# A graph kernel's node stage and last stage, done in groups of 512 nodes inside the two loops over edges

**Profiler page.** The page is one execution under the profiler, slowest core; times in us unless marked ns, Lnnn a source line. Parts: engine busy times, 40 slices in busy tenths (PEclk is TensorE's granted clock), DMA queues, the critical chain, the costliest instruction groups (busy, mean ns, idle before and its releaser), DMA issues. The chain is left out here.

```text
span 4282.5 us, 81315 instructions
## 1 busy us (share of the span) xinstructions
PE 3484.9 (81%) x24167; PEld 3252.2 (76%) x24167; DVE 2213.4 (52%) x5557; ACT 1715.3 (40%) x2766; POOL 3070.1 (72%) x3202
## 2 busy tenths in 40 slices
PE   6888777777777777778678888888888888888888
PEld 3877777777777777777557888888888888888885
DVE  3767777676767777777473333333333333333333
ACT  3655556555555555565352222222222222222223
POOL 4777777777777777777337777777777777777771
PEclk9999999999999999999785555555555555555557
DMA  5333333333333333333232222222222222222221
GB/s 165 80 72 75 73 74 73 73 75 73 75 72 75 73 75 73 74 73 74 66 92 60 58 57 57 58 57 57 58 57 57 58 57 57 57 58 57 57 57 45
DMA packets 398438, 292.81 MB, mean 68 GB/s; under 512 B 266467, under 2 KB 341755, under 8 KB 398300
## 3 DMA queue, kind: packets, MB, share of 16 engines
q0 software_dynamic: 100032, 205.87, 20.6%
q1 hardware_dynamic: 289948, 81.55, 8.4%
q10 hardware_dynamic: 8386, 4.57, 0.4%
HBM read 271.33 MB, written 20.32 MB: 68 GB/s over the span
## 5 line engine op out<-in xcount | busy, mean ns | idle before, releaser
L605 POOL DMA_INDIRECT he<-h_table,src_i x1563 | 1528.9, 978 | 488.4 <-issue 476.0
L1313 POOL DMA_INDIRECT msg<-p_table,src x1563 | 1478.3, 946 | 485.8 <-issue 476.3
L1345 PE MATMUL p_edge<-r_win,hotT 80*128 80x128 f32 x3136 | 735.7, 429 | 265.5 <-DVE msg L1430 265.2
L1430 DVE TENSOR_TENSOR msg<-msg,p_edge 128x512 f32<-128x512 f32 x392 | 252.0, 684 | 1301.3 <-DMA msg<-p_table,src 1301.1
L1345 PEld LDWEIGHTS p_edge<-r_win,hotT 80*128 80x128 f32 x3136 | 683.6, 330 | 300.7 <-issue 300.1
L1357 PE MATMUL p_sum<-hot,msg 128*128 128x80 f32 x3136 | 714.9, 423 | 0.8 <-DVE acc L1442 0.8
L1357 PEld LDWEIGHTS p_sum<-hot,msg 128*128 128x128 f32 x3136 | 693.1, 333 | 0.9 <-issue 0.9
L1392 ACT ACTIVATE msg<-msg 128x1024 f32<-128x1024 f32 x196 | 207.1, 1057 | 1016.6 <-DVE msg L1430 690.2
L650 PE MATMUL p_score<-qk_win,heT 128*128 128x80 f32 x3136 | 447.4, 265 | 0.0
L650 PEld LDWEIGHTS p_score<-qk_win,heT 128*128 128x128 f32 x3136 | 433.6, 192 | 0.0
L1386 ACT ACTIVATE hotT<-p_hot 80x512 f32<-80x512 bf16 x392 | 211.1, 588 | 532.4 <-PE p_hot L1333 532.4
(11 more groups left out here) (177 smaller groups left out, 4537.6 us busy)
## 6 DMA issues: line engine op xcount, KB each, us to landing
feat<-in_edge_attr_dram SPq DMA_DIRECT2D x196, 128.0 KB
he<-h_table,src_i POOLq DMA_INDIRECT x1563
msg<-p_table,src POOLq DMA_INDIRECT x1563
qk_win<-qk_table SPq DMA_DIRECT2D x196, 40.0 KB
qk_two<-qk_table SPq DMA_DIRECT2D x392, 20.0 KB
r_win<-r_table SPq DMA_DIRECT2D x196, 40.0 KB
qk_table<-qk SPq DMA_DIRECT2D x13, 512.0 KB, 3.2
h_table<-h_rows ACTq DMA_DIRECT2D x13, 258.0 KB, 4.1
```

Source lines behind the costliest of these rows:

```text
L605: e.indirect_dma_start(out=he[u][:, j, 0:ROW], out_offset=None, in_=h_table[:, :], in_offset=bass.IndirectOffsetOnAxis(ap=src_i[u][:, j:j ...
L1313: e.indirect_dma_start(out=msg[u][:, j, :], out_offset=None, in_=p_table[:, :], in_offset=bass.IndirectOffsetOnAxis(ap=src_i[u][:, j:j + 1 ...
L1345: mm = e.matmul(p_edge[h][:, j % 4, :], hotT[:, j * P:(j + 1) * P], r_win[u][:, :], start=True, stop=True)
L1430: e.tensor_tensor(part, part, p_edge[h][:, :, :], ALU.add).then_inc(both_done[h], 1)
```

**Old kernel.**

| what | value |
|---|---|
| profiled execution, its own time / its span | 4284.38 / 4282.5 us |
| PE / DVE / ACT / POOL busy, share of the span | 81% / 52% / 40% / 72% |
| POOL in the stretch 150 to 2040 us (layer 0), busy | 1441 of 1890 us |
| DVE / ACT / PE in that stretch, busy; granted clock | 1349 / 1110 / 1481 us; 0.99 |
| POOL in the stretch 2400 to 4180 us (layer 1), busy | 1346 of 1780 us |
| DVE / ACT / PE in that stretch, busy; granted clock | 586 / 380 / 1542 us; 0.50 |
| last stage, one group's PE work by its rows (three products, `wn2` product) | 26 x 0.67 us x 3 and 104 x 0.29 us for 13 groups |
| a table load of ACT (ACT_TABLE_LOAD) | 1283 ns |

**Computes.**

```python
# layer 0: attention over the edges of each destination
h = x @ Wx.T + bx
e = concat(edge_attr, cos(abs(node_vec[src] - edge_weight) * time_w + time_b)) @ We.T
alpha = softmax over each dst of sum(q[dst] * (k[src] + e)) / sqrt(128)
m = segment_sum((v[src] + e) * alpha, dst)
h = h + tanh(h @ A.T + m + b_ac)             # A = W_ac - W_ac.T - 0.1 I
x = layernorm(x + tanh(h))
# layer 1: an MLP on edges, a sum, an MLP on nodes
edge = relu(concat(x[src], x[dst]) @ We1 + be1) @ We2 + be2
agg = segment_sum(edge, dst)
mesh = relu(concat(x, agg) @ Wn1 + bn1) @ Wn2 + bn2
out = layernorm(x + x + mesh)
```

**Patch.** Layer 0's loop handles one group of 512 nodes in each of its last 14 turns, spread over the seven chunks; the group's first node comes from a list of 14 made at the start (`node_i`), read into a register, and is one whose sums are finished by then. A fifteenth group, at the fixed place N - 512, follows behind the last chunk. What it needs of x, hT, acc and h is moved by DMA into buffers that were free after the start of layer 0; x1 and its transpose go to DRAM (`x1_table`, `x1T_dram`) instead of staying in SBUF. Layer 1 clears `acc` on ScalarE at its start, and does the last stage in the same manner, again 14 groups in the last 14 turns and one behind. The two separate stages are gone; copies of them remain in a branch that is taken only where a chunk spans more than its window, which it did not before with this input.

Cut to its core:

```diff
             return c[0] * (16 * J) + r * (TURNS * 16 * J - skipped) + (16 * J - (skipped if is_last(c) else 0))
 
-        def chunks(e, run, apart_first=None):
+        def chunks(e, run, apart_first=None, grouped=None, ahead=0, begin=None):
+
 
             for u in range(SLOTS):
                 (apart_first or run)((0, u))
-            with e.Fori(1, TURNS - 1) as i:
+            before = FROM + ahead if grouped else TURNS - 1
+            with e.Fori(1, before) as i:
                 for u in range(SLOTS):
                     run((i, u))
+            if begin:
+                begin()
+            if grouped:
+                with e.Fori(0, TURNS - 1 - before) as k:
+                    for u in range(SLOTS):
+                        grouped((k + before, u), k)
             for u in range(SLOTS):
-                run((TURNS - 1, u))
+                if grouped:
+                    grouped((TURNS - 1, u), TURNS - 1 - before)
+                else:
+                    run((TURNS - 1, u))
...
+            def load_nodes(e, n, b):
+
+                e.wait_ge(x1_out, val(e, n * 16 + 16))
+                e.sem_inc(passed, 1)
+                e.dma_start(x_rows, x[bass.ds(b, G), :].rearrange("(b p) d -> p b d", p=P)).then_inc(node_in, 16)
+                if isinstance(b, int):
+                    e.sem_inc(node_in, 16)
+                else:
+                    e.dma_start(hT_g, hT[:, bass.ds(b, G)]).then_inc(node_in, 16)
+
+            def load_sums(e, n, b, chunks_in):
+                e.wait_ge(added, chunks_in)
+                if isinstance(b, int):
+                    e.sem_inc(acc_in, 32)
+                else:
+                    e.sem_inc(passed, 1)
+                    e.dma_start(acc_g[:, 0, :], acc[:, 0, bass.ds(b, G)]).then_inc(acc_in, 16)
+                    e.dma_start(acc_g[0:A2, 1, :], acc[0:A2, 1, bass.ds(b, G)]).then_inc(acc_in, 16)
...
+            def load_h(e, n, b):
+                e.wait_ge(anti_full, val(e, n + 1))
+                e.sem_inc(passed, 1)
+                e.dma_start(hn, h_table[bass.ds(b, G), 1:ROW].rearrange("(b p) d -> p b d", p=P)).then_inc(hn_in, 16)
...
+            def make_anti(e, n, b):
+                e.wait_ge(node_in, val(e, n * 32 + 32))
+                e.wait_ge(tab_done, val(e, n * 2 + 1))
+                part = hT[:, b:b + G] if isinstance(b, int) else hT_g
+                for k in range(GB):
+                    mm = e.matmul(p_node[:, k * D:(k + 1) * D], part[:, k * P:(k + 1) * P], aT[:, :], start=True, stop=True)
+                mm.then_inc(anti_full, 1)
+
+            def make_val(e, n, b, half):
+                if half == 0:
+                    e.wait_ge(anti_done, val(e, n + 1))
+                    e.wait_ge(acc_in, val(e, n * 32 + 32))
+                else:
+                    e.wait_ge(val_done, val(e, n * 2 + 1))
+                part = acc[:, :, b:b + G] if isinstance(b, int) else acc_g
+                for k in range(2):
+                    at = (2 * half + k) * P
+                    to = p_node[:, k * ROW:(k + 1) * ROW]
+                    e.matmul(to, part[0:A2, 1, at:at + P], we_bvT[:, :], start=True, stop=False)
+                    mm = e.matmul(to[:, 0:D], part[:, 0, at:at + P], wvT[:, :], start=False, stop=True)
+                mm.then_inc(val_full, 1)
+
+            def turn_x1(e, n):
+                e.wait_ge(val_done, val(e, n * 2 + 2))
+                e.wait_ge(xn_done, val(e, n + 1))
+                for k in range(GB):
+                    mm = e.transpose(p_node[:, k * P:(k + 1) * P], x_rows[:, k, :], ident[:, :])
+                mm.then_inc(x1_full, 1)
+
+            def make_tables(e, n, half):
+                if half == 0:
+                    e.wait_ge(x1T_done, val(e, n + 1))
+                else:
+                    e.wait_ge(tab_done, val(e, n * 2 + 2))
+                for k in range(2):
+                    at = (2 * half + k) * P
+                    mm = e.matmul(p_node[:, 2 * k * D:2 * (k + 1) * D], x1T_g[:, at:at + P], we1[:, :, :], start=True, stop=True)
+                mm.then_inc(tab_full, 1)
+
+            def update(e, n):
+                e.wait_ge(val_done, val(e, n * 2 + 2))
+                e.sem_inc(passed, 1)
+                e.activation(pre, pre, ACT.Tanh).then_inc(upd_done, 1)
+
+            def outs(e, n):
+                e.wait_ge(h2_done, val(e, n + 1))
+                e.sem_inc(passed, 1)
+                e.activation(hn, hn, ACT.Tanh).then_inc(outs_done, 1)
+
+            def roots(e, n):
+                e.wait_ge(mv_done, val(e, n + 1))
+                e.sem_inc(passed, 1)
+                e.activation(std[:, :], mv[:, :, 1:2].rearrange("p b o -> p (b o)"), ACT.Sqrt, bias=eps_c[:, 0:1]).then_inc(root_done, 1)
+
+            def copy_x1T(e, n):
+                e.wait_ge(node_out, val(e, n * 48 + 16))
+                e.wait_ge(x1_full, val(e, n + 1))
+                e.sem_inc(passed, 1)
+                e.activation(x1T_g[:, :], p_node[:, :], ACT.Copy).then_inc(x1T_done, 1)
+
+            def add_anti(e, n):
+                e.wait_ge(anti_full, val(e, n + 1))
+                e.tensor_tensor(pre, rows_of(p_node[:, :]), bac_b[:, :].unsqueeze(1).broadcast_to([P, GB, D]), ALU.add).then_inc(anti_done, 1)
+
+            def add_val(e, n, half):
+                n1 = val(e, n * 2 + half + 1)
+                e.wait_ge(val_full, n1)
...
+                e.wait_ge(rden_done, n1)
+                for k in range(2):
+                    here = pre[:, 2 * half + k, :]
+                    op = e.scalar_tensor_tensor(out=here, in0=vals[:, k, 0:D], scalar=rden[:, k:k + 1], in1=here, op0=ALU.mult, op1=ALU.add)
+                op.then_inc(val_done, 1)
...
+            def add_update(e, n):
+                e.wait_ge(hn_in, val(e, n * 16 + 16))
+                e.wait_ge(upd_done, val(e, n + 1))
+                e.tensor_tensor(hn, hn, pre, ALU.add).then_inc(h2_done, 1)
+
+            def moments(e, n):
+                n1 = val(e, n + 1)
+                e.wait_ge(outs_done, n1)
+                e.wait_ge(node_in, val(e, n * 32 + 32))
+                e.tensor_tensor(x_rows, x_rows, hn, ALU.add).then_inc(y_done, 1)
+                e.wait_ge(y_done, n1)
+                e.sem_inc(passed, 1)
+                for k in range(GB):
+                    op = e.bn_stats(stats[:, k, :], x_rows[:, k, :])
+                op.then_inc(stats_done, 1)
+                e.wait_ge(stats_done, n1)
+                e.sem_inc(passed, 1)
+                for k in range(GB):
+                    op = e.bn_aggr(mv[:, k, :], stats[:, k, :])
+                op.then_inc(mv_done, 1)
...
+            def normal(e, n):
+                n1 = val(e, n + 1)
+                e.wait_ge(root_done, n1)
+                e.reciprocal(rstd[:, :], std[:, :]).then_inc(rstd_done, 1)
+                e.wait_ge(rstd_done, n1)
+                for k in range(GB):
+                    here = x_rows[:, k, :]
+                    op = e.tensor_scalar(here, here, mv[:, k, 0:1], rstd[:, k:k + 1], ALU.subtract, ALU.mult)
+                op.then_inc(xn_done, 1)
+
+            def copy_tables(e, n, half):
+                e.wait_ge(tab_full, val(e, n * 2 + half + 1))
+                e.wait_ge(node_out, val(e, n * 48 + 16))
...
@@ layer 0, SyncE, PE, ACT, DVE @@
+                            def begin_group(k):
+                                b = pick_node(e, k)
+                                load_nodes(e, k, b)
+                                load_sums(e, k, b, val(e, (k + FROM) * SLOTS - 1))
+
+                            def end_group(k, b):
+                                store_x1T(e, k, b)
+                                store_tables(e, k, b)
+
+                            def load_grouped(c, k):
+                                load(c)
+                                if c[1] == 1:
+                                    load_h(e, k, pick_node(e, k))
+                                elif c[1] == 5:
+                                    store_x1(e, k, pick_node(e, k))
+                                elif c[1] == 6:
+                                    end_group(k, pick_node(e, k))
+                                    begin_group(k + 1)
+
+                            chunks(e, load, apart_first=lambda c: None, grouped=load_grouped, ahead=1, begin=lambda: begin_group(0))
+                            b = pick_node(e, GROUPS - 1)
+                            load_h(e, GROUPS - 1, b)
+                            store_x1(e, GROUPS - 1, b)
...
+                        def step_grouped(c, k):
+                            step(c, k)
+                            if c[1] == 0:
+                                make_anti(e, k, None)
+                            elif c[1] in (1, 2):
+                                make_val(e, k, None, c[1] - 1)
+                            elif c[1] in (5, 6):
+                                make_tables(e, k, c[1] - 5)
+                            apart_tensor(e, GROUPS, TOP_NODE)
...
```

(210 more changed lines are left out.)

614 lines of the change are left out of this document (250 added, 364 removed).

**Predicted.** GpSimd's gathers were taken to set the pace in both loops, so only time without gathers could be saved: 4277 - 95 (between loops) - 47 (end) + 20 (overruns, start, slower gathers) = 4155 us, range 4115 to 4215.

**After the run.** Slower: a run takes 1.3% more time than it did.

The changed kernel takes 4335.05 us (median of six runs, 4331.78 to 4336.89) against 4277.58 us for the kernel before beside it: 1.0133 of its time, 95% interval 1.012 to 1.0146. It is slower, and 120 us above the range.

A forecast was written before the change was run, and what follows sets the result against it.

The forecast's parts named there:

- gain between the loops: Between layer 0's last gather and layer 1's first: of 173 us, the 13 groups of the node stage go, saving about 95 us.
- gain at the end: Behind layer 1's last gather: of 80 us, a drain of 12, one group of 17 and a store of 4 remain; saves about 47.
- 20 us against them: Whole kernel: added cost, 10 us for turns that overrun and 10 for a longer start and slightly slower gathers.
- slack of 15 us: Layer 0's loop: the chunk's work waits 2.1 us a chunk for gathered rows, 15 us a turn, available for a group.
- 7 us of added work: Layer 0's turns: a group adds some 7 us on DVE, 7 on PE and 5 on ACT, with some stalls across engines.
- it just fits: Layer 0's turns: a group's work, some 7 us on DVE and PE, stays inside the 15 us waited for gathers.
- 10 us on those that overrun: Both loops' 14 turns with a group: an allowance of 10 us for turns exceeding the gathers' pace.
- 10 us for a longer start and slower gathers together: Start and gather loops: an allowance of 10 us for a longer start and slightly slower gathers.
- forecast remainder: Between the loops: about 42 us of drain, 28 for the fifteenth group, some 8 of block start and first loads stay.
- Layer 1's groups: Layer 1's turns: PE waits 9 us a turn, against some 7 for a group at half clock, so it just fits.
- The instructions that a group adds: Layer 0's turns, follow-up rival: added instructions hold the turn near 80 us, time above 4290 with hT earlier; no chance given.
- The forecast's slower way: Layer 0's second half: new stalls halve TensorE's clock, its work doubles beyond GpSimd's pace, about 4650 us; slower overall given 0.07.

**Why the prediction was wrong.**

The forecast was 4155 us, faster by 122; the kernel took 4335, slower by 57. Its sum had a gain between the loops, a gain at the end, and 20 us against them. The gain at the end was right, and that between the loops came to 63 of 95 us. The step that failed is the one that set a turn's slack of 15 us against 7 us of added work on each engine, named the stalls between engines without a price, said of layer 0's turns "it just fits" and put 10 us on those that overrun. Layer 0 took 152.8 us more from its first gather to its last.

**The main cause.** In the second half of layer 0 each turn of seven chunks takes 83.4 us instead of 71.4, because PE, which works in order, stops for 11.4 us in every turn for the copy of the group's 512 columns of hT, and that comes on top of other stalls. With two copies issued earlier, that of hT by one chunk and that of the group's sums (`acc`) ahead of the stores in their chunk, and all the work and all the transfers kept, the kernel took 4171 us: 164 us less than the changed kernel (some 4 of them because the kernel before, too, was that much faster beside it), and 0.9757 of the kernel before; a turn then took 72.9 us.

**Why the copy is late.** SyncE's queue issues it behind eleven other transfers. Of one turn: the sums of a chunk free its slot, whose first load goes out at 1291.34 us; then six more loads, three stores, the load of x, and hT at 1301.51. PE has the data at 1305.2 and had been ready since 1294. The queue's own issues take 5.3 of these 10.2 us; two of the gaps, 1.3 and 1.4 us, stand where the code reads a node's number into a register. The rest of the wait is the landing: 3.7 us, with the DMA engines 0.90 busy by it and by the stores and loads issued just before it. With the copy alone put ahead of these stores and of the load of x, in the same chunk, it landed a median of 2.4 us after its issue instead of 3.9, the wait fell to 6.1 us, and the turn from 83.4 to 78.5. The Trainium skill, "Perfetto Trace Analysis", section "What 'DMA-bound' means", counts the DMA sequencer, the issuing engine's own track, as a limit apart from the 16 DMA engines. The trace agrees in that most of the delay, 10.2 of 13.9 us, passed before the copy was issued; it differs in that the track was not solid, and in that the order of the issues, not their sum, did the harm: with two copies moved ahead and nothing taken away, a turn lost 10.5 of the 12 us.

**Why 11 us did not vanish in the slack.** The prediction compared a slack of 15 us a turn (the wait for gathered rows) with 7 us of added work on an engine, and named the stalls without a price. A chunk's step without gathers to wait for is 8.3 us, so a turn has 71.4 - 7 x 8.3 = 13 us in hand. The group's own steps are 21.9 us where PE waits for hT (13.6 over), 15.8 where the layernorm passes VectorE, ScalarE, VectorE and PE in one chunk (7.5 over), 10.9 in the next chunk, where x1's transpose is copied and the first tables are made (2.6 over), and some tenths in the others: 25 us in all, 12 more than the slack, as measured. Each part alone is less than the slack or about it. Two runs show that it is the sum: with the wait kept at 11.7 us a turn and the rest of the groups' arithmetic left out, GpSimd waited 0.3 us in 840 and the kernel took 4186 us; with the work kept and only hT moved one chunk earlier, it took 4226 us. With both copies earlier and all the work kept, a turn of 72.9 us is again paced by the gathers, though the steps of 15.8 us are still in it.

**The next wait.** That moving hT alone gave 109 us (4226 us) and not all was itself a miss: the copy of the sums, issued after it, then held PE for 4.0 us a turn. A wait that ends first is not seen in the trace until the longer one is gone.

**The start.** The prediction had 10 us for a longer start and slower gathers together. PE waited 23.8 us at the first chunk for four small transfers issued behind 28 window loads, and GpSimd later 24.8 us for a slot where it had waited 6.3. Moved ahead of the window loads, they gave 17.6 us. Seven slots did not absorb it: an engine that sets the pace by working without a pause never makes up for idle time.

**What was right.** Behind the last gather 34.5 us remained, against 80.8 before; the forecast gain was 47, the measured 46.3. Between the loops the forecast remainder was 78 us; it is 109.4 in the changed kernel, where the arithmetic is several chunks behind when the gathers end (PE turns the last chunk's `top_j` 61 us after the last gather, 21 in the kernel before), and 77.3 with the two copies earlier. Layer 1's groups cost nothing, as forecast: 1952.2 us from its first gather to its last, 1954.5 before. With both copies and the start loads earlier the kernel takes 4153.6 us, where the forecast had 4155, and the terms agree too: its profile shows 97 us gained between the loops, 48 at the end and 18 lost in layer 0, where the forecast had 95, 47 and 20. That is another kernel than the one forecast, so it confirms the prices of these terms and not the claim that the groups fit as they were placed.

**The rivals.** The instructions that a group adds do not hold the turn: with all of them in place it takes 72.9 us once the copies are early. The forecast's slower way, that the clock falls to half in layer 0, came in part: from 1200 to 2040 us the granted clock is 0.87, and was 0.99. But it is no cause of this size: with the wait kept and the work left out it is 0.89, and GpSimd sets the pace all the same; with both copies early, 0.92. The price put on that way, 4650 us, is also lower than its own terms give: 784 us of PE work doubled in 1000 us add 568 to 4155, which makes some 4720.

**What is still open.** With both copies early a turn is 72.9 us and not 71.4, and a gather takes 995 ns there, and 974 before. The groups' transfers are not the reason: in the waits for hT, when they come in their burst, a gather takes 946 ns. The longer gathers stand beside operations of VectorE, but which of these hold a gather up, and why more do so in the turns with a group, was not tried by itself.

**What to carry to other kernels.**

Work that is put into a loop paced by another engine is free only if the sum of its stalls, not only of its instructions, stays under the pace's slack: list each place where an in-order engine waits for something that the new work brings, add them up over a turn, and compare. For a transfer, count from the event that permits its issue and add every issue ahead of it in that queue; then order the queue by who waits, loads for an in-order engine first, stores last. A copy whose source is long ready belongs a step earlier, on a semaphore of its own, and constants belong ahead of the loads that they would wait behind.

**What the runs showed of the hardware.**

TensorE's granted clock fell in one wait of 11 us: it was 1.00 of full speed in the stretch before, 0.63 as the mean of 4.5 us in the wait and 0.50 in its last 3.7 us, which is the lower of its two levels (1.2 of 2.4 GHz), and 0.67 as the mean of the 4.8 us behind it. Its next work, four f32 products of 128 columns, took 2.07 us; with hT one chunk earlier, and no wait, the same took 1.10 us.

GpSimd's issue of an indirect gather of 128 rows was longer only beside work of VectorE, not beside DMA traffic. In layer 0, from 1200 to 2040 us, the traces of all seven kernels hold 601 gathers during which VectorE did nothing: they took 944 ns in the mean and 956 at most. All of the 893 that took over 1000 ns had an operation of VectorE beside them; in the kernel before, the 82 beside the operation that makes `score` took 1145 ns in the mean. Traffic does not order them: the mean of all gathers was 974 ns at 74 GB/s in the kernel before, 1016 ns at 102 GB/s with the wait kept and the work left out, and 995 ns at 105 GB/s with both copies early; in the 8 us before each landing of hT in the changed kernel, with the DMA engines 0.90 busy at the end of one such wait, it was 946 ns. At eight gathers a chunk, 1016 against 974 ns is 2.4 us a turn.
